# Second attention of a four-layer chain: two heads per pass in half-array matmuls instead of one

**Profiler page.** One profiled execution on the slowest core, in us unless ns is written; L12 is line 12 of the kernel. 1 busy time (PEld: TensorE's weight loads), 2 busy tenths in 40 slices (PEclk: granted clock), 3 DMA queues, 4 the chain that ended last, 5 costly groups with the idle time before them and its releaser, 6 DMA issues. The chain is left out here.

```text
span 3514.7 us, 62993 instructions
## 1 busy us (share of the span) xinstructions
PE 3069.0 (87%) x19255; PEld 1506.4 (43%) x19255; DVE 2309.1 (66%) x3487; ACT 1837.3 (52%) x3534; POOL 2101.0 (60%) x1733
## 2 busy tenths in 40 slices
PE   2889898989888885777777699999999999999798
PEld 2444444444444443445444233333333333333466
DVE  3667677667667674774774666666666666666587
ACT  2555455555455453563562355555555555555387
POOL 3445455545545553551551588888888888888431
PEclk7999999999999997898898799999999999999799
DMA  3000000000000001110110000000000000000010
GB/s 79 1 2 1 2 1 2 1 2 1 2 2 1 2 1 43 27 24 26 27 24 16 1 1 0 0 0 0 0 0 0 0 0 0 0 0 0 13 25 24
DMA packets 41813, 30.70 MB, mean 9 GB/s; under 512 B 20542, under 2 KB 34416, under 8 KB 41584
## 3 DMA queue, kind: packets, MB, share of 16 engines
q1 hardware_dynamic: 41584, 27.91, 3.4%
HBM read 17.41 MB, written 1.05 MB: 5 GB/s over the span
## 5 line engine op out<-in xcount | busy, mean ns | idle before, releaser
L834 POOL TENSOR_TENSOR at_acc_pool<-at_acc_pool,at_pT 128x512 f32<-128x512 f32 x640 | 855.1, 1336 | 188.2 <-ACT at_pT L962 117.9
L1025 DVE TENSOR_REDUCE at_negm<-ps 128x1 f32<-128x2048 f32 x263 | 602.8, 2292 | 370.0 <-PE ps L893 368.3
L962 ACT ACTIVATE at_pT<-ps 128x512 f32<-128x512 f32 x1028 | 556.6, 593 | 467.3 <-PE ps L851 462.1
L487 DVE TENSOR_REDUCE at_pm<-ps 128x1 f32<-128x512 f32 (+3 forms) x655 | 380.5, 602 | 375.8 <-PE ps L382 214.7
L320 POOL TENSOR_TENSOR at_acc_pool<-at_acc_pool,at_pT 128x512 f32<-128x512 f32 (+1 forms) x320 | 377.8, 1180 | 360.2 <-ACT at_pT L595 336.3
L905 PE MATMUL ps<-at_pT,V 128*64 128x512 f32 x2048 | 495.9, 605 | 0.0
L595 ACT ACTIVATE at_pT<-ps 128x512 f32<-128x512 f32 (+1 forms) x641 | 348.4, 552 | 175.6 <-PE ps L366 84.6
L850 PE MATMUL ps<-at_q_hh,k_lh 128*128 128x512 f16 x1028 | 394.2, 383 | 2.6
L851 PE MATMUL ps<-at_q_lm,k_hm 128*128 128x512 f16 x1028 | 390.1, 380 | 0.0
L390 PE MATMUL ps<-at_pT,at_V 128*64 128x512 f32 (+1 forms) x1280 | 348.2, 625 | 0.0
L359 PE MATMUL ps<-at_q_hl,at_k_hh 128*128 128x512 f16 (+1 forms) x642 | 240.0, 374 | 50.6 <-ACT at_pT L595 39.3
(11 more groups left out here) (281 smaller groups left out, 6169.0 us busy)
## 6 DMA issues: line engine op xcount, KB each, us to landing
loc_vs<-loc_v SPq DMA_DIRECT2D x64, 128.0 KB, 2.3
moe_w<-L_ffn_w SPq DMA_DIRECT2D x16, 256.0 KB, 3.0
loc_wqkv<-L_ffn_wqkv SPq DMA_DIRECT2D x3, 768.0 KB, 5.3
wo<-L_attn_wo SPq DMA_DIRECT2D x2, 512.0 KB, 9.3
WoD<-L_attn_Wo SPq DMA_DIRECT2D x2, 512.0 KB, 5.9
out<-x SPq DMA_DIRECT2D x4, 256.0 KB, 2.3
loc_h<-xf SPq DMA_DIRECT2D x8, 127.0 KB
loc_wo<-L_ffn_wo SPq DMA_DIRECT2D x3, 256.0 KB, 6.2
```

What stands on the lines that cost most here:

```text
L487: nc.vector.tensor_reduce(pm[:, g, m, c:c + 1], ps[:, M_BANK + n % M_BANKS, 0:tiles * P], AX_X, ALU.max).then_inc(m_taken, 1)
L834: namespace.tensor_tensor(mine[:], pT[a % RING][:] if a is not None else mine[:], pT[b % RING][:], ALU.add)\
L962: nc.scalar.activation(pT[t % RING][:], ps[:, ST + t % 2, :], ACT.Exp).then_inc(probs_ready, 1)
L1025: nc.vector.tensor_reduce(negm[:, n % GROUPS, m:m + 1], ps[:, M:M + 4, :].rearrange("p b n -> p (b n)"), AX_X, ALU.max, negate=True).then_ ...
```

**Starting point.**

- median of 3 runs: 3516.25 us (3508.81 to 3516.28)
- the profiled execution: 3516.47 us, span 3514.7 us
- TensorE matmul busy: 3069.0 us (87%)
- VectorE busy: 2309.1 us (66%)
- ScalarE busy: 1837.3 us (52%)
- GpSimd busy: 2101.0 us (60%)

**Reference program.**

```python
x = x + _L0_attn_ref(_layernorm(x), ...)
x = x + _L0_ffn_ref(_layernorm(x), ...)
x = x + _L1_attn_ref(_layernorm(x), ...)
x = x + _L1_ffn_ref(_layernorm(x), ...)

def _L1_attn_ref(x, Wq, bq, Wk, bk, Wv, bv, Wo, bo):
    D_MODEL, H, DK, DV = (128, 16, 64, 64)
    q = (x @ Wq + bq).reshape(B, S, H, DK)
    k = x @ Wk + bk
    v = x @ Wv + bv
    scores = jnp.einsum('bshd,btd->bhst', q, k) / np.sqrt(DK)
    w = jax.nn.softmax(scores, axis=-1)
    out = jnp.einsum('bhst,btd->bshd', w, v).reshape(B, S, H * DV)
    return out @ Wo + bo
```

**Modification.** The loop runs over 8 pairs of heads; the two heads of a pair lie on the two halves of the partitions. Scores are four products of 64 rows for each head, in the two halves of the array at once, with a separate one for the maximum; one exponential covers both heads (128x1024) in a ring of 8. A cycle is two steps, 8 cycles to a group. Maxima are taken from two banks at a time, twice a cycle, and reduced once more per group. Queries, denominators, the turn and the projection are done once for both heads; the denominators come out spread over all partitions, so the reciprocal is taken of 128x512 and multiplied into the output before the projection. VectorE has five of 16 exponentials to add where it had four. The stage before lays out k, the weights and the biases to suit (left out below).

```diff
-    plan = SharedPlan([3, 7, 11, 15])
-    CY, NS, NC = 4, GROUPS * NT, GROUPS * 4
-    RING = 16
-    M, ST, O, X = 0, 4, 6, 7
+
+    plan = PairSums([3, 6, 9, 12, 15])
+    PAIRS, GC = HEADS // 2, 8
+    NS, NC, NM = GROUPS * NT, GROUPS * GC, GROUPS * QG * CHUNK
+    RING, AHEAD = 8, 26
+    M, ST, O, X = 0, 2, 6, 7
     ident, ident16 = const["ident"], const["ident16"]
-    WoD, WqT, bqs, k_lh, k_hm, V = (make[n] for n in ("WoD", "WT", "bq", "k_lh", "k_hm", "V"))
+    WqT, WoP, bqs, k_h, k_l, V = (make[n] for n in ("WqT", "WoP", "bqs", "k_h", "k_l", "V"))
+    HALVES = (slice(0, HD), slice(HD, P))
...
-        pT = [sb(f"pT{r}", [P, QG * P], F32) for r in range(RING)]
-        negm = sb("negm", [P, GROUPS, QG], F32)
...
-        m2 = sb("m2", [P, GROUPS, QG, 2], F16)
-        unit = sb("unit", [P, 1], F32)
-        rden = sb("rden", [P, QG], F32)
-        acc = {who: [sb(f"acc_{who}{n}", [P, QG * P], F32) for n in range(2)] for who in ("pool", "dve")}
-        oT = [sb(f"oT{n}", [P, QG * P], F32) for n in range(2)]
+        pT = [sb(f"pT{r}", [P, 2, QG * P], F32) for r in range(RING)]
+        pm = sb("pm", [P, QG, 2, CHUNK], F32)
...
+        m2 = sb("m2", [P, QG, HD + 2], F16)
...
+        ones = sb("ones", [P, HD], F32)
+        acc = {who: [sb(f"acc_{who}{n}", [P, 2, QG * P], F32) for n in range(2)] for who in ("pool", "dve")}
+        rden, oU, oT = (sb(n, [P, QG * P], F32) for n in ("rden", "oU", "oT"))
...
-        q_hh, q_lm = sb("q_hh", [P, T], F16), sb("q_lm", [P, T], F16)
+        q_h, q_l, q_m = (sb(n, [P, T], F16) for n in ("q_h", "q_l", "q_m"))
...
-        def batch_of(c):
-
-            g, r = divmod(c, CY)
-            return (g + 2, r - 1) if r else (g + 1, QG - 1)
+        def chunks_of(c):
+
+            return [(n, *divmod(n, QG * CHUNK)) for n in (2 * c + AHEAD, 2 * c + 1 + AHEAD)]
...
         def add_probs(eng, namespace, who, i, c):
 
             for n, (b, g, a) in enumerate(plan.sums[who]):
-                if b // CY != c:
+                if b // 2 != c:
...
                     pe.wait_ge(m_out, group(i, n))
                     pe.wait_ge(q_ready, group(i, n))
                 pe.wait_ge(probs_ready, step(i, t - 2))
-                bank, k = ps[:, ST + t % 2, :], slice(kt * P, (kt + 1) * P)
-                nc.tensor.matmul(bank, k_lh[:, k], q_hh[:, columns(n)], start=True, stop=False)
-                nc.tensor.matmul(bank, k_hm[:, k], q_lm[:, columns(n)], start=False, stop=True).then_inc(st_ready, 1)
+                k, q, bank = slice(kt * P, (kt + 1) * P), columns(n), ST + t % 2 * 2
+                for lhs, rhs, first, last in ((k_h[:, k], q_h, True, False), (k_l[:, k], q_h, False, False),
+                                              (k_h[:, k], q_l, False, False), (unit[:], q_m, False, True)):
+                    for h, rows in enumerate(HALVES):
+                        mm = nc.tensor.matmul(ps[:, bank + h, :], lhs[rows], rhs[rows, q], start=first, stop=last)
+                mm.then_inc(st_ready, 1)
+
+            def for_maximum(i, n, g, r):
+
+                if r == 0:
+                    pe.wait_ge(q_out, group(i, g))
+                pe.wait_ge(m_taken, count(i, NM, n - 1))
+                m, c = divmod(r, CHUNK)
+                first = g % GROUPS * QG * P + m * P
+                for h, rows in enumerate(HALVES):
+                    mm = nc.tensor.matmul(ps[:, M + h, :], q_h[rows, first:first + P], k_h[rows, c * 512:(c + 1) * 512], start=True, stop=True)
+                mm.then_inc(m_ready, 1)
+
+            def values(i, c):
+
+                g, r = divmod(c, GC)
+                if r == 0:
+                    pe.wait_ge(oU_out, group(i, g - 1))
+                pe.wait_ge(probs_ready, step(i, 2 * c + 1))
+                for t in (2 * c, 2 * c + 1):
+                    kt = t % NT
+                    for h, rows in enumerate(HALVES):
+                        mm = nc.tensor.matmul(ps[rows, O, :], V[:, kt, :], pT[t % RING][:, h, :], start=(kt == 0), stop=(kt == NT - 1))
+                mm.then_inc(pv_done, 1)
 
             def queries(i, n):
 
-                pe.wait_ge(wq_staged, i * 3 + 3 + n // GROUPS * 3)
+                pe.wait_ge(wq_staged, count(i, 3, n // GROUPS * 3 - 1))
                 nc.tensor.matmul(ps[:, X, :], wq_h[:].rearrange("p a e -> p (a e)"), xnT[:, columns(n)],
                                  start=True, stop=True).then_inc(q_made, 1)
 
             def denominators(i, n):
 
                 pe.wait_ge(merged, group(i, n))
-                for m in range(QG):
-                    mm = nc.tensor.matmul(ps[:, X, m:m + 1], acc["dve"][n % 2][:, m * P:(m + 1) * P], const["ones"][:],
-                                          start=True, stop=True)
+                for h, rows in enumerate(HALVES):
+                    mm = nc.tensor.matmul(ps[rows, X, :], ones[:], acc["dve"][n % 2][:, h, :], start=True, stop=True)
                 mm.then_inc(den_ready, 1)
 
             def turn_maxima(i, n):
                 pe.wait_ge(m2_ready, group(i, n))
                 bank16 = ps[:, X, :].bitcast(F16)
                 for a in range(QG):
-                    mm = nc.tensor.transpose(bank16[HD:HD + 2, a * P:(a + 1) * P], m2[:, n % GROUPS, a, :], ident16[:])
+                    mm = nc.tensor.transpose(bank16[0:HD + 2, a * P:(a + 1) * P], m2[:, a, :], ident16[:])
                 mm.then_inc(turned, 1)
 
-            def project(i, n, head):
-
-                pe.wait_ge(oT_out, group(i, n))
+            def project(i, n, pair):
+
+                pe.wait_ge(oT_ready, group(i, n))
                 for m in range(QG):
-                    mm = nc.tensor.matmul(ps[:, X, m * P:(m + 1) * P], oT[n % 2][:, m * P:(m + 1) * P], WoD[:, head, :],
+                    mm = nc.tensor.matmul(ps[:, X, m * P:(m + 1) * P], oT[:, m * P:(m + 1) * P], WoP[:, pair, :],
                                           start=True, stop=True)
                 mm.then_inc(y_ready, 1)
 
...
-            def for_maximum(i, n, m):
-
-                if m == 0:
-                    pe.wait_ge(q_out, group(i, n))
-                pe.wait_ge(m_taken, count(i, NC, QG * n + m - 1))
-                first = n % GROUPS * QG * P + m * P
-                cols = slice(first, first + P)
-                for pair in range(2):
-                    lower, upper = 2 * pair, 2 * pair + 1
-                    nc.tensor.matmul(ps[:, M + lower, :], q_hh[0:HD, cols], k_hm[0:HD, lower * 512:(lower + 1) * 512], start=True, stop=True)
-                    mm = nc.tensor.matmul(ps[:, M + upper, :], q_hh[HD:P, cols], k_lh[HD:P, upper * 512:(upper + 1) * 512], start=True, stop=True)
-                mm.then_inc(m_ready, 1)
-
-            def values(i, c):
-
-                g, r = divmod(c, CY)
-                if r == 0:
-                    pe.wait_ge(oT_out, group(i, g - 1))
-                pe.wait_ge(probs_ready, step(i, CY * c + CY - 1))
-                for a in range(CY):
-                    t = CY * c + a
-                    kt, half = t % NT, slice(a % 2 * HD, (a % 2 + 1) * HD)
-                    mm = nc.tensor.matmul(ps[half, O, :], V[:, kt, :], pT[t % RING][:], start=(kt < 2), stop=(kt >= NT - 2))
-                mm.then_inc(pv_done, 1)
-
             def body(i, c, ghost=False):
-                g, r = divmod(c, CY)
-                for t in (CY * c + 4, CY * c + 5):
-                    if not ghost or t >= NS:
-                        scores(i, t)
+                g, r = divmod(c, GC)
                 if r == 0:
                     if ghost and g == GROUPS - 1:
                         pe.wait_ge(q_out, group(i, g + 1))
                     pe.wait_ge(y_added, group(i, g - 2))
                     queries(i, g + 2)
-                if r == 1 and not ghost:
-                    pe.wait_ge(q_out, group(i, g + 2))
-                    denominators(i, g - 1)
-                if r == 2 and (not ghost or g == GROUPS - 1):
+                if r == 4 and (not ghost or g == GROUPS - 1):
                     if ghost:
                         pe.wait_ge(q_out, group(i, g + 2))
                     else:
                         pe.wait_ge(rden_ready, group(i, g - 1))
                     turn_maxima(i, g + 1)
-                if r == 3 and not ghost:
+                if r == 6 and not ghost:
                     pe.wait_ge(m_out, group(i, g + 1))
                     project(i, g - 1, i + 1 if g else i)
-                for t in (CY * c + 6, CY * c + 7):
+                (n0, g0, r0), (n1, g1, r1) = chunks_of(c)
+                if not ghost or g0 >= GROUPS:
+                    for_maximum(i, n0, g0, r0)
+                for t in (2 * c + 2, 2 * c + 3):
                     if not ghost or t >= NS:
                         scores(i, t)
-                n, m = batch_of(c)
-                if not ghost or n >= GROUPS:
-                    for_maximum(i, n, m)
+                if not ghost or g1 >= GROUPS:
+                    for_maximum(i, n1, g1, r1)
                 if not ghost:
```

(173 more changed lines are left out.)

26 lines of the change are left out of this document (13 added, 13 removed).

**Forecast.** The prediction took TensorE to bound the second attention: 38 us of its work plus 4 us lost waiting for VectorE make 42 a pair-group, 1.8 over 40.14, times 32: +58 us, 3574; it predicted 3570 us, 3485 to 3608.

**Effect.** New time over old: 1.0373, so slower.

The kernel after the change takes 3644.23 us (median of 4 runs, 3634.79 to 3651.68), the kernel before 3513.07 us beside it: ratio 1.0373, 95% interval 1.0344 to 1.0402. It is 131 us slower.

What follows compares the result with a forecast made beforehand.

Steps and rivals of the forecast that it cites:

- a sum that was slower by 58: Whole second attention: 38 us of TensorE plus 4 lost is 42, 1.8 over 40.14, times 32: +58 us.
- The wait that it named: Fourth cycle: VectorE's addition, reciprocal and multiplication hold back the single-buffered maxima banks, 4 us lost in each of 32 pair-groups.
- The reciprocal takes 3.4 us: VectorE, fourth cycle: reciprocal of 128x512 estimated at 2.3 to 4 us, 3.4 likeliest, from at least 4.2 ns an element.
- TensorE gets its banks 4 us late in that cycle: Fourth cycle: TensorE wants the maxima banks 4.4 us after its start and gets them after about 8.4.
- TensorE's own work falls from 40.1 to 38 us a pair-group: Second attention: only small products are saved, two sets at 6.0 us becoming one at about 3.1; 40.14 becomes about 38.
- the 5.0 us for maxima and switches between tile shapes: TensorE, each pair-group: 16 pairs of maxima at 3.7 us and switches between tile shapes at 1.3 us.
- If the reciprocal took 0.6 us like other operations, the kernel would take 3490 us: Strongest opposing case, fourth cycle: 1.3 us lost instead of 4, pair-group 39.3 us; chance of a faster kernel 0.30.

**Why the prediction was wrong.**

The main cause of the slower kernel is what VectorE does between two reductions of the row maxima in one of eight cycles: an addition, a reciprocal of 128x512 (3.35 us) and a multiplication, while TensorE waits for the single pair of banks that hold the maxima. The wait is 3.7 us in each of 32 pair-groups (a pair of heads with 512 queries; 118 us in all), and the lower clock behind it costs about 2.05 us more: with useless matmuls that only fill the wait the kernel took 3579 us instead of 3644. With the same reciprocals taken in four pieces in four cycles, and the multiplication in a later one, it took 3489 us, less than the 3513 to 3516 of the kernel before; with the reciprocal and the multiplication replaced by one copy it took 3465 us.

The prediction was 3570 us, 3485 to 3608, from a sum that was slower by 58; measured were 3644, slower by 131. The wait that it named is there; the sum left out what follows that wait and what lies around the loop, and it had TensorE's own work too dear. Point by point:

- *The reciprocal takes 3.4 us, from the difference between 4 and 8 elements.* Right: 3.35 us. The two tiny instructions, 183 ns for 4 elements and 200 for 8, were enough to see that an element costs at least 4.2 ns and not 1, so at least some 2.3 us. That 3.4 was picked out of a range of 2.3 to 4 follows from nothing worked out in the prediction, and that it came so close is luck.
- *TensorE gets its banks 4 us late in that cycle.* Right: it had finished at about 2511.7 us, turned the maxima in 0.4 us, and got them at 2515.8; 3.7 us idle.
- *TensorE's own work falls from 40.1 to 38 us a pair-group.* Too little credit. The loop took 1385.9 us; less 118 us of this wait, 12.2 us of another, 18.5 us at the loop's edge and 66 us for the clock, 1171 us are left, 36.6 us each; the kernel with one copy in place of reciprocal and multiplication, in which the clock never fell, gives 36.5 by itself. I had taken 0.23 us for every pair of half-array scores, from the rows of the maxima; in a row of scores they start every 0.216 us, which is 0.9 us of the 1.4. Most of the rest is in the 5.0 us for maxima and switches between tile shapes, which came to 4.3. This term made the forecast some 45 us too slow, and hid part of the next errors. With 36.6 in its place the same sum gives 40.6 us a pair-group, 15 us slower in all, hardly a change: that the forecast was clearly slower rests on this error, and it came true by terms that the sum left out, so the direction is in part luck.
- *The sum has only that wait in it.* This is the step that failed: 38 us of own work and 4 us of wait make 42, times 32, with nothing for what follows the wait and for what lies outside the loop's steady run. Four terms were missing, 129 us together. The clock, at 0.51 for 3.2 us behind the idle time: about 66 us. The start of the stage: it fills the pipeline with 25 rounds of maxima one after another, each 1.93 us from the next, before the first scores, where 6 of about 3.4 us did before, so the first product with the values comes 58.5 us after the first product for queries instead of 27.9: 28 us net. The edge of the loop: two gaps of 1.3 to 1.8 and 1.1 to 1.4 us in each of 7 returns to its start, 18.5 us, where the kernel before had none. The start of the eighth cycle, where TensorE waits 0.38 us for a reduction behind an addition of exponentials and that of the output, and the end: 12 and 4.5 us. Less the 45 us of own work and 10 us of wait (4 against 3.7) that were too much, this is the gap between the 58 us of the sum and the 135 of the spans, to within 3 us.
- *If the reciprocal took 0.6 us like other operations, the kernel would take 3490 us.* This did not hold either. With a copy of 0.68 us in its place the kernel took 3589 us, since the multiplication then ran into GpSimd's addition (2.12 us instead of 0.69) and the clock still fell.

The terms, in us against the kernel before: own work (40.1 - 36.6) x 32 = -112; waits for VectorE +118 and +12; clock +66; loop's edge +18.5; start and end +32. The sum is +135, as the spans say (135.1). The own work is what was left over in the loop, so the sum closes by construction there; the 36.5 us of the kernel with the one copy, and the 4.13 us of the cycle behind the wait once the clock holds, bear the own work and the clock out apart from it.

The edge of the loop was not tested. One round of the loop has 968 matmul records on TensorE and as many weight loads (2362.7 to 2536.9 us), where the kernel before had 409 and 408. By the Trainium skill, "Runtime: NRT & Kernel Launch", section "Instruction fetch mechanics", TensorE's instruction memory holds 2048 instructions, and a taken branch whose target is not in the current window of two pages (of 256 instructions) stalls for the fetch. The trace agrees in part: the gaps are in the body that comes near 2048 alone, but the body before is longer than two pages as well and shows none. No run here shows the cause; every variant of the longer body kept the gaps, at 17 to 18 us in all.

**What to carry to other kernels.**

Work that is done once for two heads instead of twice saves busy time, but it may come as one long instruction, and between two steps of a single-buffered hand-over its length counts in full: check the busiest cycle of the side engine, not its busy share (67% here). With its work spread over the cycles the same engine was 82% busy and TensorE hardly waited. Price the idle time of TensorE twice, for itself and for the slow matmuls behind it, and price the fill of a deeper pipeline. Split such an instruction over cycles that have room, and expect that a shorter link in a chain uncovers a collision that the long one had covered.

**What the runs showed of the hardware.**

- VectorE's reciprocal of float32 takes 3.35 us for 128x512 out of PSUM and 0.94 us for 128x128 out of SBUF, so by the difference about 6.3 ns for each element of a partition; a copy of 128x512 from PSUM took 0.68 us and a multiplication of that shape 0.69.
- A multiplication of 0.69 us on VectorE with both inputs in SBUF took 2.12 us when it began under a GpSimd addition of SBUF tiles, and ended 0.55 us after it. A reciprocal out of PSUM and GpSimd's addition ran side by side, at 3.35 and 2.74 us; such an addition takes 2.36 us elsewhere, and this one began 0.5 us before the end of an addition on VectorE.
- After 2.20 and 1.45 us of idle time with 0.41 us of work between them, TensorE ran at a granted clock of 0.51 for 3.2 us; after one idle stretch of 2.66 us as well, for 3.5 us. With the idle time filled the clock stayed at 1.00, and so it did with one copy in place of reciprocal and multiplication, where no wait for VectorE was longer than 0.5 us and no gap longer than 1.5.
- Pairs of float16 matmuls in the two halves of the array start every 0.216 us in a row, as full ones do (0.22), so that two heads at half the rows cost what one product of all rows costs.
